# Value products of two query tiles in one burst, with ten exponential tiles in turn and values read in place

## The diff under test

`values` is called for two query tiles in a row behind every eighth tile, and at the end for the last two. `Pt` becomes ten tiles used in turn, eight of its own and two in `hT`, an activation buffer that this stage doesn't use otherwise. `Vh`, its zeroing and its eight copies are gone: the weights of a value product are 32 neighbouring columns of `V` from the head's first one on, the head's nine and 23 that belong to other heads, whose outputs aren't read. `V` has 32 columns more, which are zeroed. The fold's place in the stream and the division's are as they were.

```diff
-def attend_quads(nc, tag, b, QT, KT, V, L, attn, con, s_near, s_rest, fill=None):
+def attend_quads(nc, tag, b, QT, KT, V, L, attn, con, spare, s_near, s_rest, fill=None):
...
-    RR, AHEAD = 3, 4
+    RR, AHEAD, PR = 3, 4, 10
...
-        Pt = ph.sb("Pt", [P, 2, J, N])
+        own_pt = ph.sb("Pt", [P, PR - 2, N])
+        Pt = [own_pt[:, i, :] for i in range(PR - 2)] + [spare[:, i * N:(i + 1) * N] for i in range(2)]
...
-        Vh = ph.sb("Vh", [P, QT_N, J, 32])
...
                     pe.wait_ge(s_exp, (g + 1) * J * 2)
-                    if qt == 0:
-
-                        pe.wait_ge(s_vh, hq + 1)
+                    if g == 0:
+                        pe.wait_ge(s_vh, 1)
                     if g and g % GRP == 0:
 
                         pe.wait_ge(s_os, g // GRP)
                     for kt in range(QT_N):
                         for j in range(J):
-                            last = nc.tensor.matmul(psO[32 * j:32 * j + 32, (qt % GRP) * P:(qt % GRP + 1) * P], Vh[:, kt, j, :],
-                                                    Pt[:, qt % 2, j, kt * P:(kt + 1) * P], start=kt == 0, stop=kt == QT_N - 1)
+                            last = nc.tensor.matmul(psO[32 * j:32 * j + 32, (qt % GRP) * P:(qt % GRP + 1) * P], V[:, (kt * H + hq * J + j) * W:(kt * H + hq * J + j) * W + 32],
+                                                    Pt[(g * J + j) % PR][:, kt * P:(kt + 1) * P], start=kt == 0, stop=kt == QT_N - 1)
                     last.then_inc(s_pv, 1)
...
                     turned(u)
                     if u + AHEAD < QUADS * NTILE:
                         scores(u + AHEAD)
-                    if u % J == 1 and u > J:
+                    if u % (2 * J) == 1 and u > J:
+                        values(u // J - 2)
                         values(u // J - 1)
                     for c in range(FOLDS - 1):
                         if u == fold_tile(c):
                             to_rows(c)
+                values(QUADS * QT_N - 2)
                 values(QUADS * QT_N - 1)
                 to_rows(FOLDS - 1)
...
-                nc.gpsimd.memset(Vh[:], 0.0).then_inc(s_clear, 1)
-                pool.wait_ge(s_clear, 1)
-
-                def quad(hq, first=False):
-                    for i in range(NTILE):
-                        j = i % J
-
-                        pool.wait_ge(s_z, hq * NTILE + (i + 1))
-                        nc.gpsimd.tensor_tensor(touch[:, 2, j:j + 1], m[:, j:j + 1], m[:, j:j + 1], ALU.add)
-                        nc.gpsimd.tensor_scalar(Z[:, j, :], Z[:, j, :], -1.0, m[:, j:j + 1], ALU.mult, ALU.add).then_inc(s_sub, 1)
-                        if i == 4:
-                            if not first:
-
-                                pool.wait_ge(s_pv, hq * QT_N)
-                                nc.gpsimd.tensor_tensor(touch[:, 1, 0:1], Vh[:, 0, 0, 31:32], Vh[:, 0, 0, 31:32], ALU.add)
-                            nc.gpsimd.tensor_copy(Vh[:, :, :, 0:W], V[:, :, bass.ds(hq * J, J), :]).then_inc(s_vh, 1)
...
+                nc.gpsimd.memset(V[:, QT_N * H * W:], 0.0).then_inc(s_vh, 1)
+                for u in range(QUADS * NTILE):
+                    j = u % J
+
+                    pool.wait_ge(s_z, u + 1)
+                    nc.gpsimd.tensor_tensor(touch[:, 2, j:j + 1], m[:, j:j + 1], m[:, j:j + 1], ALU.add)
+                    nc.gpsimd.tensor_scalar(Z[:, j, :], Z[:, j, :], -1.0, m[:, j:j + 1], ALU.mult, ALU.add).then_inc(s_sub, 1)
...
-                    if j == 0 and g >= 2:
-
-                        act.wait_ge(s_pv, g - 1)
+                    if u >= PR:
+
+                        act.wait_ge(s_pv, (u - PR) // J + 1)
...
-                        nc.scalar.activation(Pt[:, g % 2, j, half * (N // 2):(half + 1) * (N // 2)], psT[:, half_item(u, half) % RR, :], ACT.Exp).then_inc(s_exp, 1)
+                        nc.scalar.activation(Pt[u % PR][:, half * (N // 2):(half + 1) * (N // 2)], psT[:, half_item(u, half) % RR, :], ACT.Exp).then_inc(s_exp, 1)
```

More of the change, by code:

```diff
@@ L251, in attend_quads @@
         psO = ph.pb("psO", [P, GRP * P])
-        (s_s, s_z, s_sub, s_t, s_exp, s_pv, s_vh, s_os, s_f, s_rz, s_div, s_clear) = (
-            ph.sem(n) for n in "s z sub t exp pv vh os f rz div clear".split())
+        (s_s, s_z, s_sub, s_t, s_exp, s_pv, s_vh, s_os, s_f, s_rz, s_div) = (
+            ph.sem(n) for n in "s z sub t exp pv vh os f rz div".split())
         with nc.Block() as block:
@@ L365, in _ @@
             def _(pool):
-                nc.gpsimd.memset(Vh[:], 0.0).then_inc(s_clear, 1)
-                pool.wait_ge(s_clear, 1)
-                def quad(hq, first=False):
-                    for i in range(NTILE):
-                        j = i % J
-                        pool.wait_ge(s_z, hq * NTILE + (i + 1))
-                        nc.gpsimd.tensor_tensor(touch[:, 2, j:j + 1], m[:, j:j + 1], m[:, j:j + 1], ALU.add)
-                        nc.gpsimd.tensor_scalar(Z[:, j, :], Z[:, j, :], -1.0, m[:, j:j + 1], ALU.mult, ALU.add).then_inc(s_sub, 1)
-                        if i == 4:
-                            if not first:
-                                pool.wait_ge(s_pv, hq * QT_N)
-                                nc.gpsimd.tensor_tensor(touch[:, 1, 0:1], Vh[:, 0, 0, 31:32], Vh[:, 0, 0, 31:32], ALU.add)
-                            nc.gpsimd.tensor_copy(Vh[:, :, :, 0:W], V[:, :, bass.ds(hq * J, J), :]).then_inc(s_vh, 1)
-                quad(0, first=True)
-                for hq in range(1, QUADS):
-                    quad(hq)
+                nc.gpsimd.memset(V[:, QT_N * H * W:], 0.0).then_inc(s_vh, 1)
[4 more added lines that the diff above has]
+                    nc.gpsimd.tensor_scalar(Z[:, j, :], Z[:, j, :], -1.0, m[:, j:j + 1], ALU.mult, ALU.add).then_inc(s_sub, 1)
             @block.scalar
@@ L1954, in sandwich @@
                 QT, KT = pb_.sb("QT", [P, H, N], BF16), pb_.sb("KT", [P, H, N], BF16)
-                V = pb_.sb("V", [P, QT_N, H, DH + 1])
+                Vf = pb_.sb("V", [P, QT_N * H * (DH + 1) + 32])
+                V = Vf[:, 0:QT_N * H * (DH + 1)].rearrange("p (t h d) -> p t h d", t=QT_N, h=H)
                 L = pb_.sb("L", [P, QT_N, N])
@@ L1959, in sandwich @@
                 project(nc, f"p0{b}", b, xn, w[:, 0:C], w[:, C:2 * C], w[:, 2 * C:3 * C], QT, KT, V, idf, qd[b], kd[b], s_near, s_rest, -SCORE_SCALE, pre=(wp, bp, preT), logits=(npi, L), later=(X, agg, rstd) if b == 0 else None)
-                attend_quads(nc, f"t0{b}", b, QT, KT, V, L, y, con, s_near, s_rest, (zp, fill_q, fill_k, s_fill) if b == 0 else None)
+                attend_quads(nc, f"t0{b}", b, QT, KT, Vf, L, y, con, hT, s_near, s_rest, (zp, fill_q, fill_k, s_fill) if b == 0 else None)
         middle(nc, "o0", y, wo, bo, xn, X, xr, hT, rt, logits, idf)
```

## The program it belongs to

```python
logits = jnp.einsum('bnc,bmc->bnm', pre, pre) / jnp.sqrt(jnp.float32(c))
...
score = jnp.einsum('bhnd,bhmd->bhnm', q, k) / jnp.sqrt(jnp.float32(dh))
final_logits = pi[0] * logits[:, None, :, :] + score
attn = jax.nn.softmax(final_logits, axis=-1)
out = jnp.einsum('bhnm,bhmd->bhnd', attn, v)
```

## Baseline

| what | value |
|---|---|
| median of 3 runs | 1451.33 us (1447.53 to 1456.83) |
| the profiled execution, time / span | 1451.28 / 1449.5 us |
| 380 to 560 us: PE / DVE / ACT / POOL busy | 179.19 / 118.68 / 108.48 / 124.31 of 180 us |
| granted TensorE clock there | 1.00 |
| ScalarE exponential of half a tile (L406) | 597 ns mean, 512 of them |
| GpSimd copy into `Vh` (L381) | 456 ns mean |

### One profiled run, no edit

The page is one execution under the profiler, slowest core; times in us unless marked ns, Lnnn a source line. Parts: engine busy times, 40 slices in busy tenths (PEclk is TensorE's granted clock), DMA queues, the critical chain, the costliest instruction groups (busy, mean ns, idle before and its releaser), DMA issues. The chain is left out here.

```text
span 1449.5 us, 37586 instructions
## 1 busy us (share of the span) xinstructions
PE 1252.9 (86%) x14185; PEld 894.7 (62%) x14185; DVE 908.6 (63%) x2666; ACT 795.4 (55%) x1574; POOL 732.4 (51%) x1369
## 2 busy tenths in 40 slices
PE   5999999889999997408699617999999999999957
PEld 2688888737888886303477402566666666666645
DVE  5666666456666675681232256788887887878652
ACT  3566556545565654300232144777777777777743
POOL 1667767516777773007164612555555566555500
PEclk9999999989999999558799956999999999999979
DMA  8620000063000000451145356987877666666301
GB/s 231 95 46 2 2 2 2 2 115 61 2 3 2 2 2 2 130 205 50 62 88 107 36 127 191 271 239 224 239 222 222 200 199 217 202 204 208 116 1 30
DMA packets 116477, 158.02 MB, mean 109 GB/s; under 512 B 15480, under 2 KB 102392, under 8 KB 114880
## 3 DMA queue, kind: packets, MB, share of 16 engines
q1 hardware_dynamic: 109512, 150.74, 36.7%
q0 software_dynamic: 6784, 4.87, 2.4%
HBM read 87.73 MB, written 67.83 MB: 107 GB/s over the span
## 5 line engine op out<-in xcount | busy, mean ns | idle before, releaser
L357 DVE CUSTOM_DVE_ANT_0 t_Z<-t_psS,a0b_L 128x1024 f32<-128x1024 f32 x256 | 311.9, 1220 | 132.0 <-issue 113.9
L406 ACT ACTIVATE t_Pt<-t_psT 128x512 f32<-128x512 f32 x512 | 278.1, 597 | 194.2 <-PE t_psT L297 193.4
L375 POOL TENSOR_SCALAR t_Z<-t_Z,t_m 128x1024 f32<-128x1024 f32 x256 | 287.7, 1124 | 0.0
L843 ACT ACTIVATE t_Pt<-t_psT 128x512 f32<-128x512 f32 x384 | 216.2, 600 | 105.3 <-PE t_psT L647 66.4
L297 PE MATMUL t_psT<-idf,t_Z 128*128 128x128 f32 x2048 | 270.4, 275 | 0.0
L297 PEld LDWEIGHTS t_psT<-idf,t_Z 128*128 128x128 f32 x2048 | 237.4, 141 | 48.4 <-issue 10.3
L633 PE MATMUL t_psS<-a1b_KT,a1b_QT 72*128 72x512 bf16 (+3 forms) x672 | 212.6, 337 | 11.7 <-DVE t_mm L735 9.8
L738 DVE TENSOR_REDUCE t_mm<-t_psS 128x1 f32<-128x512 f32 x256 | 175.5, 686 | 0.2 <-PE t_psS L633 0.2
L286 PE MATMUL t_psS<-a0b_KT,a0b_QT 72*128 72x512 bf16 x512 | 154.7, 384 | 5.8 <-PEq L81 3.3
L818 POOL TENSOR_SCALAR t_Zb<-t_Zb,t_neg 128x384 f32<-128x384 f32 (+1 forms) x256 | 138.9, 559 | 6.6
L647 PE MATMUL t_psT<-idf,t_Zb 128*128 128x128 f32 x704 | 132.6, 279 | 0.0
(11 more groups left out here) (360 smaller groups left out, 1778.8 us busy)
## 6 DMA issues: line engine op xcount, KB each, us to landing
t_A<-relative_rows SPq DMA_DIRECT2D x192, 192.0 KB, 3.2
relative_rows<-t_rows SPq DMA_DIRECT2D x172, 192.0 KB, 2.7
relative_rows<-hT SPq DMA_DIRECT2D x84, 192.0 KB, 2.7
t_A<-relative_rows SPq DMA_DIRECT2D x64, 128.0 KB, 2.8
a1b_QT<-query_parts SPq DMA_DIRECT2D x24, 192.0 KB
x_B<-in_b SPq DMA_DIRECT2D x1, 4096.0 KB
x_A<-in_a SPq DMA_DIRECT2D x1, 4096.0 KB
a0b_QT<-query_parts SPq DMA_DIRECT2D x6, 576.0 KB
```

The costliest lines, as they stand in the source:

```text
L357: nc.vector.tensor_tensor_reduce(out=Z[:, j, :], in0=psS[:, u % 2, :], in1=L[:, qt, :], scale=1.0, scalar=3e38, op0=ALU.add, op1=ALU.min, ...
L375: nc.gpsimd.tensor_scalar(Z[:, j, :], Z[:, j, :], -1.0, m[:, j:j + 1], ALU.mult, ALU.add).then_inc(s_sub, 1)
L406: nc.scalar.activation(Pt[:, g % 2, j, half * (N // 2):(half + 1) * (N // 2)], psT[:, half_item(u, half) % RR, :], ACT.Exp).then_inc(s_exp, 1)
L843: nc.scalar.activation(Pt[q % PR], psT[:, unit_item(G, i) % RR, :], ACT.Exp).then_inc(s_exp, 1)
```

## Expected

The prediction took TensorE to set the first attention stage's pace, busy 179.19 of 180 us. Sum: 1451.3 - 10.2 (vanished bursts) - 2.4 (tails) + 7 (folds) = 1446 us, range 1438 to 1455.

## Timing with the edit

Change in run time: -0.42%.

The changed kernel takes 1444.15 us (median of 20 runs, 1438.69 to 1453.84); the kernel before, in 20 runs beside it, 1449.82 (1444.92 to 1459.0). The ratio is 0.9958, with a 95% interval from 0.9943 to 0.9972, or about 6 us less. The profiled execution took 1445.18 us; its span is 1443.4, against 1449.5 before.

The account below looks back on a forecast made before the run.

Parts of the forecast that it names:

- 1446 us, faster, but within 1%: Whole kernel: 1446 us forecast, range 1438 to 1455; chance 0.79 within 1%, 0.12 faster and 0.09 slower by over 1%.
- Each burst that vanishes saves 0.34 us: TensorE, first attention stage: 30 value bursts vanish inside both batches' loops, each saving 0.34 us of entry and exit, 10.2 us.
- The tail saves 1.2 us in each batch: End of each batch: the next-to-last burst covers the wait for the last exponentials, two halves of 0.597; 2.4 us in all.
- Each of 14 folds gives back 0.5 us, because the fold now stands ahead of VectorE's tile and TensorE waits for the division: At the folds: division ends about 206.6, TensorE wants the buffer about 206.1; 14 folds cost about 0.5 us each, 7 us.
- The copies of the values were not waited for: GpSimd's value copies, no longer made: nothing waited for them, so no gain from their removal.
- The longer burst starves nothing: Behind the paired burst: four turned-ready tiles wait, 5.2 us of work; VectorE and GpSimd keep 1.31 us a tile.
- The other way, a fold that costs a whole tile of 1.31 us: Rival: VectorE never regains the division's time before the next burst; 14 folds cost 18 us, kernel 1457; no separate chance given.

## Review

### Why the prediction was right, and which of its sizes were off

The main cause of the measured 0.9958 is the pairing of the bursts on TensorE, which sets the pace of the stage. With the pairing alone undone, and everything else of the change kept, the kernel took 1450.01 us, 1.0004 of before (0.9986 to 1.0023), and 96 of the 128 tiles of the first batch, a stretch at the full clock, took 177.08 us, where the changed kernel took 175.79 and the kernel before 177.04. The attribution rests on that stretch: the whole times of the kernels with and without the pairing lie too close for it.

- *1446 us, faster, but within 1%.* Measured 1444.15, in the range of 1438 to 1455, and 0.42% faster. That the sum came within 2 us is partly luck: its terms missed by as much and cancel, as shown below, and a second comparison of the same kernels gave 0.9990 (0.9970 to 1.0010). Four comparisons of kernels with paired bursts and the fold where the change leaves it, two with the value copies and two without, run from 0.9958 to 0.9990.
- *Each burst that vanishes saves 0.34 us.* Right in the mechanism, too large: a pair cost 3.78 us over plain tiles and two single bursts 4.06, so 0.28, and 30 of them 8.4 us instead of 10.2. With the fold and the division moved out of the way, behind the next burst, 96 tiles with 12 pairs took 173.64 us against 177.04 before, again 0.28 for each pair. Entering a burst is not a wait for ScalarE, which the trace names for 0.42 us of idle weight loads ahead of it: the exponentials that the burst of 182.71 needed were over at 180.41. The 0.34 took the row of 64 weight loads, 1.69 us, as the whole price of 64 products. That row spans from the first load to the last and leaves out the step to the next one; in a burst of 128 the second 64 cost 3.78 - 2.03 = 1.75. The Trainium skill, "TensorEngine Tiling (Array Packing)", section "Key Properties", says that changing the tiling mode drains TensorE. The timeline is in line with that: the products write four groups of 32 columns, the turned tiles use the full array, and the loads behind a burst, single or paired, show 0.20 us of idle time once. That the drain is what these 0.20 us are is not shown.
- *The tail saves 1.2 us in each batch.* Right in the mechanism, too large: 0.98. The wait for the last exponentials was 0.81 us, a bracket that the trace before has at 559.43, and not two whole halves of 0.597; the other 0.17 goes with the burst that no longer stands alone.
- *Each of 14 folds gives back 0.5 us, because the fold now stands ahead of VectorE's tile and TensorE waits for the division.* Right in the mechanism, too large: 0.36. The division was over 2.36 us after the start of the scores (144.00 to 146.36) instead of 2.6, as the reciprocal began at 145.79, by the row 0.07 us before VectorE's tile ended. That left 0.18 us beyond the due start of the turned tile; another 0.15, from the end of the division to that start at 146.51, was not in the sum, and the next tile was 0.03 late too. With the fold and the division moved behind the next burst the wait was gone and 96 tiles took 2.15 us less, for six folds.
- *The copies of the values were not waited for.* With the copies back beside the pairing, 96 tiles took 175.79 us, as without them, and the kernel 1446.20 us against 1447.89 for the changed kernel on the same chip.
- *The longer burst starves nothing.* Behind a burst of 3.63 us (135.51 to 139.14) the turned tiles started 1.37 and then 1.31 us apart, as behind a single burst (184.59, 185.96, 187.27), and TensorE's matmuls waited neither for GpSimd nor for ScalarE.
- *The other way, a fold that costs a whole tile of 1.31 us.* It didn't happen; the tile behind the late one was back at 1.34, and the next at 1.30.

The terms that were too large nearly cancel, two savings against one loss: for a batch 15 x 0.28 + 0.98 - 7 x 0.36 = 2.66 us, where the prediction had 5.1 + 1.2 - 3.5 = 2.8. Measured in the first batch, from the first scores to the last fold: 242.03 and 242.39 us in two executions before, 239.34 and 239.69 in two after, 2.7 less.

What the prediction left out is how far the whole moves by itself. In the second batch the same work took 244.25 and 247.12 us in two executions of the unchanged kernel, and 246.38 and 248.21 of the changed one, with 3.4 to 13.7 us at the lower clock level near its start. So the gain of the second batch is shown only in its stretch at the full clock (96 tiles in 177.04 us before and 175.88 after) and in its tail, not in its total, and what makes the two whole-program ratios differ, 0.9958 and 0.9990, stays open.

### What to carry to other kernels

Where an engine alternates between two kinds of work, price the switch from the starts of the rows, over the whole repeating pattern, and not from the length of one row: 0.28 us a switch is worth 8 us if it comes 30 times. Before regrouping such bursts, look at what used the old burst as its cover: a division behind a tile of another engine was free in the shadow of a burst and cost 0.36 us out of it, and moving it to the next burst got that back. And a gain below half a per cent is read from a stretch that repeats at a steady clock, here 96 tiles of the first batch that agreed within 0.02 us between executions, since the whole program moved by more than the gain.

### What the runs showed of the hardware that was not expected

The granted clock at the start of the second batch differs from execution to execution of one kernel: 3.4 and 6.8 us at 1.2 GHz in two executions of the kernel before, 6.8 and 17.1 in two of the kernel with paired bursts and the values still copied. TensorE had been less busy just before: in the 33 us between the batches its matmuls were busy for 25.8 to 27.6 us in six executions, and in the steady stretch from 380 to 560 us for 179.19 of 180. The weights of the value products start at every ninth column of a row instead of at every 32nd, and 23 of their 32 columns hold other heads' values instead of zeros; neither showed in the time, with 1.95 us for the row of 64 in both forms.
